# A transformer layer on one core: the start, the weight loads, the drain and the queries' projection moved

## The chip, the cores and the metric

The kernel runs on 1 core of one Trainium2 chip. The metric is the time of one execution on the device, in microseconds. The kernel before took 1108.02 us (median of 3 runs, 1107.98 to 1108.72).

## The reference

The input x is [32, 256, 128] float32: 32 batches of 256 tokens with 128 features. A condition c [32, 128] gives six modulation rows per batch.

```
mod = silu(c) @ wmod                        # 6 rows of 128 per batch: sa, ca, ga, sb, cb, gb
ga, gb = sign(g) * max(|g|, 0.25)
h = layernorm(x) * (1 + ca) + sa
q, k, v = h @ W.T + b                       # reshaped (not transposed) to 16 heads x 256 x 8
qk = where(|window| 128, q @ k.T, 0) / sqrt(8);  att = softmax(qk) @ v
x = x + ga * att
h = layernorm(x) * (1 + cb) + sb
gate = softmax(h @ w_gate.T), top 2 of 8 experts
x = x + gb * sum over the two experts of gate_e * (gelu(h @ W1_e + b1_e) @ W2_e + b2_e)
```

## The kernel before, in words

The program has one instruction stream per engine (TensorE, DVE, ScalarE, GpSimd, and SP, which only issues DMAs); every order between them is a semaphore written out by hand. On one engine, an instruction that waits holds up all that follows it in that stream. There is no planner: the order inside a slot is the order of the code.

It has four stages.

Setup. SP loads the weights (w_nat), the biases, c_in and wmod_sb, then x; GpSimd clears k_diag and q_pack and builds constants; silu(c) is computed (c_exp, siluT); TensorE makes the modulation columns in pB (L1362) and the modulation rows in pS1 (L1366); then comes the first chunk: layernorm (normalise), transposes (tokens), modulation (modulate), projection of keys and queries (project, L1390), bias copy (flatten, L1210).

Attention. The 32 batches are 16 chunks of 2 batches. A chunk has 8 slots, and one slot treats one group of 4 heads: 128 slots, and 15 more that let the pipeline run out. In slot G TensorE computes the scores of group G (scores(0) to scores(3), L1427 and L1430, into the banks pS1a and pS1b in turn), the shift by the row maximum of group G-1 (pB, L1478 and L1481), the shifted scores of group G-2 (L1442, into pS2a and pS2b in turn), the weighting of group G-3 (weigh_values, L1463) and a transposition of group G-4 (L1523). DVE takes the row maxima (maxima(0) to maxima(3), L1013) and writes nshift (L1067), which the next slot's shift needs. ScalarE copies q_shift and takes four exponentials into probs (L1257). GpSimd masks probs (L763, L765), which the weighting needs. Slot s of chunk T also carries work of other chunks, by `s`: at s 4 the tokens and values of chunk T+2, at s 5 the projection of its keys and, at the end of the slot, of its queries (`project(T + 2, 1)`), at s 5 and 6 their bias copies on ScalarE. In slots 4 and 5 weigh_values stands ahead of scores(3), in the others at the end of the slot. The projected rows take a way through DRAM: write_flat (L500), read_compact (L507), the high copy on ScalarE (round_high, L1216, keys at s 0, queries at s 2), the low copy on DVE (remainder, L868), write_image (L520), read_keys and read_queries (L528, L535, k_diag and q_pack). All of these DMAs are issued by SP in one queue, at s 6 and 7 of the chunk before and s 0 to 4.

In every fourth slot (j is the slot modulo 4) a batch is finished: at j 3 GpSimd adds the sums (head_sums, L421, L426) and makes the rows of the batch before (row_terms, L431, L436, h_rows), at s 7 behind layer_power (L681, L683); at j 0 DVE inverts the denominators (rden, L1057) and GpSimd makes x_res (result); at j 1 TensorE transposes h_rows (L1494); then come the gate, the top 2 and the place of each row, and GpSimd scatters the rows to x_expert with indirect DMAs (scatter_rows, L749).

SP also issues late_load (L563 to L568) in slots 6 to 13: for each expert 130 KB of padding rows, 256 KB of w1, 256 KB of w2, 64 KB of b2. ScalarE's exponentials of slot 2 wait until mod_rows is in DRAM.

Experts. DVE computes a table of 71 steps (entry), each a tile of 256 rows of one expert. SP loads xs (tile_load, L639), DVE copies the expert's weights to w_ring (L1140) and computes dest (L1156), TensorE multiplies (L1577, L1595), DVE adds the bias (y_sum, L1173), GpSimd scatters to y_token (L806); dest waits for the scatter of two tiles before. Between the first tile loads SP loads fin_x (16 times 256 KB) and fin_gb (twice 512 KB).

Final. Each of 16 tiles of 512 tokens adds its two rows of y_token and x_mid and is written out.

## Time and profile before

| | |
|---|---|
| timed, median of 3 | 1108.02 us |
| profiled execution | 1111.1 us |
| its span | 1109.0 us |
| mean granted TensorE clock | 0.956 |
| busy: TensorE | 987.2 us (89%) |
| busy: DVE | 720.4 us (65%) |
| busy: ScalarE | 681.8 us (61%) |
| busy: GpSimd | 695.3 us (63%) |
| DMA | 147.45 MB, mean 133 GB/s |

The busy times are sums over the span; weight loads of TensorE overlap its matmuls and are not in its line. Setup lasts to about 46 us, attention to about 745, its drain to about 780, the experts to about 1064. The profile names an instruction by its line, its output and its input; PE is TensorE, ACT is ScalarE, POOL is GpSimd, and SPq is the issue of a DMA on SP's queue.

### The profile page before, as it was taken

To read this page: it belongs to the slowest core of one execution; us is meant where nothing else is said; L and a number is where in the kernel's file an instruction comes from. 1 tells how busy PE (TensorE), PEld (TensorE's weight loads), DVE (VectorE), ACT (ScalarE), POOL (GpSimd) and SP (SyncE) were. 2 spreads that over 40 slices of the span, in tenths; PEclk is the share of its full clock that TensorE was granted. 3 is DMA by queue.
4 is the path that set the end of the run, shared out by engine and by line. 5 is a ranking of instruction groups with operands and counts; after the bars stand their busy time and mean duration, and the time that the engine had idled before them with its cause. 6 is when DMAs were issued, how large, how long until landed. Compare 5 with 4: busy or idle time off the path is not lost.

```text
span 1109.0 us, 26485 instructions
## 1 busy us (share of the span) xinstructions
PE 987.2 (89%) x7913; PEld 776.3 (70%) x7913; DVE 720.4 (65%) x2392; ACT 681.8 (61%) x1709; POOL 695.3 (63%) x972
## 2 busy tenths in 40 slices
PE   5388879999999999999999999972789999999967
PEld 2266667777777777777777777751689999988942
DVE  3365657777787777777778778756455555555525
ACT  3166757777777777777877876762346556555510
POOL 9224467777777877877877878865245555554520
PEclk9588989999999999999999999995899999999989
DMA  3779857567567576576486476111652222222148
GB/s 80 176 155 222 188 134 171 139 155 169 127 175 160 125 184 156 106 198 153 103 197 150 111 189 138 50 41 41 175 138 67 69 72 69 67 69 67 57 158 318
DMA packets 334251, 147.45 MB, mean 133 GB/s; under 512 B 212602, under 2 KB 297924, under 8 KB 334148
## 3 DMA queue, kind: packets, MB, share of 16 engines
q1 hardware_dynamic: 323012, 124.11, 47.8%
q0 software_dynamic: 8640, 17.84, 4.7%
q10 hardware_dynamic: 2496, 4.23, 1.0%
q8 instruction: 52, 0.85, 0.3%
q14 instruction: 51, 0.42, 0.1%
HBM read 80.92 MB, written 65.13 MB: 132 GB/s over the span
## 4 chain that ended last, share of the span: by engine, by line
POOL 37%; issue 31%; DMA 13%; PE 9%; SPq 4%; DVE 3%; ACT 1%; POOLq 1%; DVEq 0%; ACTq 0%
POOL x_expert L749 11%; DMA y_token<-y_out,dest 7%; POOL probs L765 6%; POOL probs L763 3%; POOL y_token L806 3%; PE pO L1595 2%; POOL o_tmp L421 2%; POOL h2f L431 2%; POOL h_rows L436 2%; DMA fin_y<-y_token 2%; POOL h2f L454 2%; POOL x_res L458 2%; POOL h2f L449 2%; DMA flats<-flat 1%; SPq L507 1%
## 5 line engine op out<-in xcount | busy, mean ns | idle before, releaser
L806 POOL DMA_INDIRECT y_token<-y_out,dest x142 | 146.5, 1032 | 142.4 <-DVE row_gate L1157 73.9
L1013 DVE TENSOR_REDUCE row_max<-pS1a 128x2 f32<-128x512 f32 x256 | 174.9, 683 | 64.2 <-PE pS1a L1430 63.1
L1013 DVE TENSOR_REDUCE row_max<-pS1b 128x2 f32<-128x512 f32 x256 | 174.4, 681 | 64.3 <-PE pS1b L1430 62.0
L763 POOL TENSOR_SCALAR_AFFINE_SELECT probs<-probs 128x512 f32<-128x512 f32 x128 | 99.2, 775 | 142.5 <-ACT probs L1257 142.1
L1257 ACT ACTIVATE probs<-pS2b 128x512 f32<-128x512 f32 x256 | 155.3, 607 | 26.0 <-PE pS2b L1442 25.8
L1257 ACT ACTIVATE probs<-pS2a 128x512 f32<-128x512 f32 x256 | 153.5, 600 | 4.5 <-DMA mod_rows<-mod_sb 4.0
L1427 PE MATMUL pS1a<-k_diag,q_pack 128*128 128x256 f32 x512 | 131.7, 339 | 21.3 <-DMA q_pack<-images 17.0
L1595 PEld LDWEIGHTS pO<-w_ring,hidT 128*128 128x128 f32 x1136 | 135.8, 192 | 16.4 <-issue 13.5
L1595 PE MATMUL pO<-w_ring,hidT 128*128 128x128 f32 x1136 | 140.9, 277 | 6.2 <-DVE y_sum L1173 6.2
L749 POOL DMA_INDIRECT x_expert<-h_rows,row_i x120 | 122.7, 1022 | 33.6 <-issue 33.6
L1463 PE MATMUL pO<-probs,v_slot 128*32 128x256 f32 x2048 | 138.9, 389 | 4.9 <-issue 4.9
L1442 PE MATMUL pS2b<-q_shift,k_diag 128*128 128x256 f32 x512 | 125.8, 327 | 6.9 <-ACT oT L1319 4.2
L1427 PEld LDWEIGHTS pS1a<-k_diag,q_pack 128*128 128x128 f32 x512 | 80.0, 194 | 67.4 <-issue 57.3
L1341 ACT ACTIVATE y_out<-y_sum,row_gate 128x128 f32<-128x128 f32 x142 | 49.2, 394 | 122.1 <-DVE y_sum L1173 122.1
L1442 PE MATMUL pS2a<-q_shift,k_diag 128*128 128x256 f32 x512 | 120.6, 317 | 2.8 <-ACT probs L1257 2.8
L1427 PE MATMUL pS1b<-k_diag,q_pack 128*128 128x256 f32 x512 | 114.1, 305 | 1.1 <-DVE row_max L1013 0.5
L1427 PEld LDWEIGHTS pS1b<-k_diag,q_pack 128*128 128x128 f32 x512 | 80.0, 193 | 22.5 <-issue 12.3
L1463 PEld LDWEIGHTS pO<-probs,v_slot 128*32 128x32 f32 x2048 | 54.0, 110 | 54.4 <-issue 19.8
L1268 ACT ACTIVATE q_shift<-pB 128x256 fp32r<-128x256 f32 x128 | 49.4, 386 | 68.9 <-PE pB L1481 68.8
L1442 PEld LDWEIGHTS pS2b<-q_shift,k_diag 128*128 128x128 f32 x512 | 80.1, 197 | 10.5 <-ACT probs L1257 5.6
L1140 DVE COPY w_ring<-experts 128x1156 f32 x71 | 54.4, 766 | 46.0 <-issue 30.6
L1442 PEld LDWEIGHTS pS2a<-q_shift,k_diag 128*128 128x128 f32 x512 | 79.8, 196 | 3.7 <-ACT probs L1257 3.3
(240 smaller groups left out, 2161.3 us busy)
## 6 DMA issues: line engine op xcount, KB each, us to landing
images<-high SPq DMA_DIRECT2D x64, 256.0 KB, 3.4
k_diag<-images SPq DMA_DIRECT2D x64, 192.0 KB
q_pack<-images SPq DMA_DIRECT2D x64, 192.0 KB
xs<-x_expert SPq DMA_DIRECT2D x71, 130.0 KB, 2.2
flats<-flat SPq DMA_DIRECT2D x32, 256.0 KB
compact<-flats SPq DMA_DIRECT2D x128, 64.0 KB, 2.6
images<-low SPq DMA_DIRECT2D x32, 256.0 KB, 2.6
fin_y<-y_token SPq DMA_DIRECT2D x16, 512.0 KB, 5.8
```

Source lines behind the costliest of these rows:

```text
L749: pool.indirect_dma_start(x_expert[:, :], bass.IndirectOffsetOnAxis(ap=row_i[:, B % RING, k, e:e + 1], axis=0), token_rows(B)[:, e, k, :], ...
L763: pool.affine_select(out=pr[:, :, P:2 * P], in_=pr[:, :, P:2 * P], compare_op=ALU.is_ge, fill=0.0, base=0, pattern=[[0, HG], [-1, P]], cha ...
L765: pool.affine_select(out=pr[:, :, 2 * P:3 * P], in_=pr[:, :, 2 * P:3 * P], compare_op=ALU.is_ge, fill=0.0, base=-1, pattern=[[0, HG], [1, P]],
L806: pool.indirect_dma_start(y_token[:, :], bass.IndirectOffsetOnAxis(ap=dest[:, (u - 1) % SU, k:k + 1], axis=0), y_out[:, (u - 1) % 2, k, :] ...
L1013: dve.tensor_reduce(row_max[:, g % 2, h, :], pS1[h % 2][:, :].rearrange("p (k j) -> p k j", k=NBLK), AX_X, ALU.max).then_inc(s_red, 1)
L1140: dve.tensor_copy(w_ring[:, r, :], experts[:, bass.ds(e, 1), :].rearrange("p o n -> p (o n)")).then_inc(s_w, 1)
L1257: act.activation(probs[:, g % 2, h, :], pS2[h % 2][:, :], ACT.Exp).then_inc(s_exp, 1)
L1268: act.activation(q_shift[:, (g - 1) % 2, :], pB[:, 0:S], ACT.Copy).then_inc(s_qscp, 1)
L1427: pe.matmul(pS1[h % 2][:, k * S:(k + 1) * S], q_pack[:, par, s, k * P:(k + 1) * P], k_diag[:, par, h, s, :], start=(k == 0), stop=False, s ...
L1442: last = pe.matmul(pS2[h % 2][:, k * S:(k + 1) * S], k_diag[:, g2 // CG, h, g2 % CG, k * P:(k + 1) * P], q_shift[:, g % 2, :], start=True, ...
L1463: last = pe.matmul(pO[SLOT * h:SLOT * h + SLOT, 0:S], v_slot[:, g3 // CG, k, g3 % CG, h, :], probs[:, (g - 3) % 2, h, k * S:(k + 1) * S], ...
L1595: last = pe.matmul(pO[:, k * E:(k + 1) * E], hidT[:, q, c, k * P:(k + 1) * P], w, start=(c == 0), stop=(c == HC - 1))
```

## The change

- Setup: the loads of the three weights and two biases are issued by ScalarE (and waited for by themselves, NLD 5); SP starts with x_in of chunk 0, then c_in, wmod_sb, x_in of chunk 1, bv_all. c_in, wmod_sb and bv_all have semaphores of their own. GpSimd does layer_power(0) between the first and second half of clear_keys(0), and layer_power(1) behind the clearing of q_pack. DVE does layer_stats(0) and layer_mean(0) first. The modulation columns are in two banks with a count each, and the modulation rows (pS1) are computed behind the projection of chunk 0.
- Chunk 0's queries: ScalarE issues the flat write, then mark_ones, then the four compact reads. The first quarter of keys and queries is read first, with the semaphore s_first; slot 0 waits for that, slot 2 for the rest.
- late_load is split. The paddings (pad_region) go to slots 1, 2, 3, 6, 7, 9, 10, 11; the weights of expert e are loaded at s 5 of chunk e + 2, ahead of write_flat of s 6.
- The order on DVE: maxima(3) and nshift stand ahead of rden; in the drain row_i and gates come at j 3 of the slot before, ahead of head_sums.
- The drain on GpSimd: the scatter of slot 128 is gone; the scatters come in slots 131, 135 and 139.
- Experts: one fin_x each goes with the two fin_gb, 14 go one by one into the loop over the later tiles; the wait for the scatters stands behind the first value_load.
- The projection of the queries is in slot 6, ahead of scores(3), its bias copy in slot 7, ahead of copy_masses and the last exponential, its flat write in slot 7 behind the keys' read_compact.

```diff
@@ -459,22 +463,17 @@
         def _(sp):
-for n, w in enumerate((wk, wq, wv)):
-    sp.dma_start(w_nat[:, n, :], w).then_inc(s_ld, 16)
-for n, b in enumerate((bk, bq)):
-    sp.dma_start(bias_nat[n:n + 1, :], b.rearrange("(o e) -> o e", o=1)).then_inc(s_ld, 16)
-sp.dma_start(bv_all[:, :], bv.rearrange("(o e) -> o e", o=1).to_broadcast([P, E])).then_inc(s_ld, 16)
-sp.wait_ge(s_pool0, 1)
-sp.dma_start(c_in[0:NB, :], cond).then_inc(s_ld, 16)
-sp.dma_start(wmod_sb[:, :, :], wmod.rearrange("k (m e) -> k m e", m=6)).then_inc(s_ld, 16)
 def load_x_at(t, par):
 load_x_at(0, 0)
+sp.wait_ge(s_pool0, 1)
+sp.dma_start(c_in[0:NB, :], cond).then_inc(s_cond, 16)
+sp.dma_start(wmod_sb[:, :, :], wmod.rearrange("k (m e) -> k m e", m=6)).then_inc(s_wmod, 16)
 load_x_at(1, 1)
+sp.dma_start(bv_all[:, :], bv.rearrange("(o e) -> o e", o=1).to_broadcast([P, E])).then_inc(s_bv, 16)
 sp.dma_start(b1_rows[:, :], b1.rearrange("x (c p) -> (x c) p", p=P)).then_inc(s_late, 16)
@@ -537,15 +536,26 @@
 write_flat(0, 0)
-write_flat(0, 1)
+read_compact(0, 0)
 store_v(0)
-read_compact(0, 0)
-read_compact(0, 1)
 write_image(0, 0)
 write_image(0, 1)
-read_keys(0, 0)
+sp.wait_ge(s_img[0], 16 * PARTS)
+sp.wait_ge(s_diag[0], 1)
+for h in range(HG):
+    sp.dma_start(k_diag[SLOT * h:SLOT * h + QROWS, 0, h, 0:GA, :].bitcast(F32).rearrange("p g i -> p (g i)"),
+                 images[0, 0, h].rearrange("d s i -> (d s) i")).then_inc(s_first, 16)
+sp.wait_ge(s_img[1], 16 * PARTS)
 sp.wait_ge(s_pool0, POOL_QZERO)
-read_queries(0, 0)
+for h in range(HG):
+    sp.dma_start(q_pack[SLOT * h:SLOT * h + QROWS, 0, 0:GA, :].bitcast(F32).rearrange("p g i -> p (g i)"),
+                 images[1, 0, h].rearrange("d s i -> (d s) i")).then_inc(s_first, 16)
+for h in range(HG):
+    sp.dma_start(k_diag[SLOT * h:SLOT * h + QROWS, 0, h, GA:CG, :].bitcast(F32).rearrange("p (a g) i -> p a (g i)", a=QUADS - 1),
+                 images[0, 1:QUADS, h].rearrange("a d s i -> (d s) a i")).then_inc(s_kd, 16)
+for h in range(HG):
+    sp.dma_start(q_pack[SLOT * h:SLOT * h + QROWS, 0, GA:CG, :].bitcast(F32).rearrange("p (a g) i -> p a (g i)", a=QUADS - 1),
+                 images[1, 1:QUADS, h].rearrange("a d s i -> (d s) a i")).then_inc(s_q, 16)
 for n in range(2):
@@ -558,10 +568,13 @@
-def late_load(e):
+def pad_region(e):
                  pad_rows[:, :, :]).then_inc(s_pad, 16)
+def late_load(e):
     sp.dma_start(experts[:, e, 0:HID], w1[e]).then_inc(s_ldx, 16)
@@ -575,8 +588,8 @@
     farther = live(T + 3, CHUNKS)
-    if isinstance(it, int) and it == 0 and 6 <= g < 6 + NE:
-        late_load(g - 6)
+    if G in (1, 2, 3, 6, 7, 9, 10, 11):
+        pad_region((1, 2, 3, 6, 7, 9, 10, 11).index(G))
     if farther and s == 1:
@@ -595,11 +608,13 @@
         store_v(T + 2)
+    if s == 5 and 2 <= T < 2 + NE:
+        late_load(T - 2)
     if ahead and s == 6:
     if ahead and s == 7:
+        read_compact(T + 2, 0)
         write_flat(T + 2, 1)
-        read_compact(T + 2, 0)
     if g % GB == 2 and live(GB * it + g // GB - 2, NB):
@@ -627,13 +642,14 @@
 sp.wait_ge(s_tab, TAB_STEPS)
-sp.wait_ge(s_sc, 16 * NB * NBLK * TOPK)
     row = sp.value_load(table[0:1, 0, bass.ds(st, 1)], min_val=0, max_val=NE * REGION - TR)
+    if isinstance(it, int) and st == 0:
+        sp.wait_ge(s_sc, 16 * NB * NBLK * TOPK)
@@ -646,13 +662,15 @@
         tile_load(1 + half, u)
-        for t in range(2 * (SU * half + u), 2 * (SU * half + u) + 2):
-            sp.dma_start(fin_x[:, t, :, :], x_mid_wide[t]).then_inc(s_fx, 16)
     sp.dma_start(fin_gb[P // 2 * half:P // 2 * half + P // 2, :, :],
                  gb_half[half, 5].unsqueeze(0).broadcast_to([P // 2, CHUNKS, E])).then_inc(s_fx, 16)
+    sp.dma_start(fin_x[:, CHUNKS - 2 + half, :, :], x_mid_wide[CHUNKS - 2 + half]).then_inc(s_fx, 16)
+assert STEPS // SU - 3 == CHUNKS - 2
 with sp.Fori(3, STEPS // SU) as it:
         tile_load(it, u)
+    sp.dma_start(fin_x[:, bass.ds(it - 3, 1), :, :].rearrange("p o a e -> p (o a) e"),
+                 x_mid_wide[bass.ds(it - 3, 1)].rearrange("o p a e -> p (o a) e")).then_inc(s_fx, 16)
 for u in range(STEPS % SU):
@@ -689,20 +707,22 @@
-def clear_keys(par):
-    for h in range(HG):
+def clear_keys(par, heads=range(HG)):
+    for h in heads:
         last = pool.memset(k_diag[:, par, h, :, :].bitcast(F32).rearrange("p g i -> p (g i)"), 0.0)
-    last.then_inc(s_diag[par], 1)
-clear_keys(0)
+    if HG - 1 in heads:
+        last.then_inc(s_diag[par], 1)
+clear_keys(0, (0, 1))
+layer_power(0)
+clear_keys(0, (2, 3))
 pool.memset(q_pack[:, 0, :, :].bitcast(F32).rearrange("p g i -> p (g i)"), 0.0).then_inc(s_pool0, 1)
-layer_power(0)
+layer_power(1)
 pool.memset(v_slot[:, :, :, :, :, :].rearrange("p a k g h d -> p (a k g h d)"), 0.0).then_inc(s_pool0, 1)
@@ -776,14 +796,15 @@
         scatter_rows(B - 4, j - 1)
-    if G == GROUPS:
-        scatter_rows(B - 4, 0)
-    if GROUPS <= G and j == 3 and live(B - 4, NB - 1):
-        for k in range(1 if B == NB else 0, NBLK):
+    if G > GROUPS and j == 3 and live(B - 4, NB - 3):
+        for k in range(NBLK):
             scatter_rows(B - 4, k)
-    if j == 3 and B - 4 == NB - 2:
+        scatter_rows(B - 3, 0)
+    if j == 3 and B - 4 >= NB - 3:
+        for k in range(1 if B - 4 == NB - 3 else NBLK, NBLK):
+            scatter_rows(B - 4, k)
         for k in range(NBLK):
-            scatter_rows(NB - 1, k)
+            scatter_rows(B - 3, k)
     if G < GROUPS:
@@ -953,6 +966,15 @@
 layer_mean(0)
+dve.wait_ge(s_act0, 1)
+step(dve.tensor_scalar(c_exp[:, :], c_exp[:, :], 1.0, None, ALU.add))
+step(dve.reciprocal(c_exp[:, :], c_exp[:, :]))
+step(dve.tensor_tensor(c_in[:, :], c_in[:, :], c_exp[:, :], ALU.mult))
+dve.wait_ge(s_ld, 16 * NLD)
+free_step(dve.tensor_copy(bias_row[:, :].rearrange("n (d c) -> n d c", d=D),
+                          bias_nat[:, :].rearrange("n (c d) -> n d c", d=D)))
+assert dve0[0] == DVE_SILU
+layer_offset(0)
...
@@ -1026,13 +1048,11 @@
         places(B - 3)
-    if j == 0 and live(B - 4, NB):
+    if G <= GROUPS and j == 0 and live(B - 4, NB):
         rows_i(B - 4, (B - 4) % RING)
         batch_offset(B - 2)
-    if j == 3 and G >= GROUPS and live(B - 1, NB):
-        head_sums(dve, B - 1)
     if live(G, GROUPS):
@@ -1052,21 +1072,26 @@
         gate_inverse(B - 3)
+    if j == 3 and G > GROUPS and live(B - 3, NB):
+        rows_i(B - 3, (B - 3) % RING)
+        gates(B - 3)
+    if j == 3 and G >= GROUPS and live(B - 1, NB):
+        head_sums(dve, B - 1)
+    if live(G, GROUPS):
+        maxima(3)
+        dve.wait_ge(s_red, HG * G + HG)
+        after(dve, s_qs, G - GB + 1)
+        after(dve, s_earg, B)
+        dve.scalar_tensor_tensor(out=nshift[:, g % GB, :, :, SHIFT].rearrange("p k h -> p h k"), in0=row_max[:, g % 2, :, :],
+                                 scalar=-1.0, in1=nfloor[:, :].unsqueeze(1).broadcast_to([P, HG, NBLK]),
+                                 op0=ALU.mult, op1=ALU.min).then_inc(s_nm, 1)
     if j == 0 and live(B - 2, NB):
             result(dve, B - 2)
-    if live(G, GROUPS):
-        maxima(3)
-        dve.wait_ge(s_red, HG * G + HG)
-        after(dve, s_qs, G - GB + 1)
-        after(dve, s_earg, B)
-        dve.scalar_tensor_tensor(out=nshift[:, g % GB, :, :, SHIFT].rearrange("p k h -> p h k"), in0=row_max[:, g % 2, :, :],
-                                 scalar=-1.0, in1=nfloor[:, :].unsqueeze(1).broadcast_to([P, HG, NBLK]),
-                                 op0=ALU.mult, op1=ALU.min).then_inc(s_nm, 1)
     if first and s == 0:
@@ -1189,7 +1214,11 @@
         def _(act):
-act.wait_ge(s_ld, 16 * NLD)
+for n, w in enumerate((wk, wq, wv)):
+    act.dma_start(w_nat[:, n, :], w).then_inc(s_ld, 16)
+for n, b in enumerate((bk, bq)):
+    act.dma_start(bias_nat[n:n + 1, :], b.rearrange("(o e) -> o e", o=1)).then_inc(s_ld, 16)
+act.wait_ge(s_cond, 16)
 act.activation(c_exp[:, :], c_in[:, :], ACT.Exp, scale=-1.0).then_inc(s_act0, 1)
@@ -1222,13 +1251,20 @@
-act.wait_ge(s_one, 1)
-mark_ones(act, 0)
 normalise(0, 0, range(NT))
-act.wait_ge(s_dve0, DVE_COLUMNS)
+act.wait_ge(s_dve0, DVE_FIRST_COLUMNS)
 modulate(0)
     flatten(0, n)
+act.wait_ge(s_flat[1], 1)
+act.dma_start(flats[1].rearrange("(h d) c x -> (d c) h x", h=HG), flat[:, 1, :, :]).then_inc(s_fw[1], 16)
+act.wait_ge(s_one, 1)
+mark_ones(act, 0)
+act.wait_ge(s_fw[1], 16)
+for a in range(QUADS):
+    rows = slice(HG * D * a, HG * D * a + HG * D)
+    act.dma_start(compact[rows, 1, :, :, :].rearrange("p c g r -> p c (g r)"),
+                  flats[1][:, :, GA * R * a:GA * R * a + GA * R]).then_inc(s_cin[1], 16)
 normalise(1, 1, range(NT))
@@ -1301,8 +1337,8 @@
         round_high(T + 1, s // 2)
-    if ahead and s in (5, 6):
-        flatten(T + 2, s - 5)
+    if ahead and s in (5, 7):
+        flatten(T + 2, s // 6)
     if live(G - 4, GROUPS) and j == 3 and G < GROUPS:
...
@@ -1394,6 +1427,10 @@
     project(0, n)
+for half in range(2):
+    last = pe.matmul(pS1[half][0:NB, 0:3 * E], siluT[:, :], wmod_sb[:, 3 * half:3 * half + 3, :].rearrange("k m e -> k (m e)"),
+                     start=True, stop=True)
+last.then_inc(s_pe0, 1)
 values(0, pS2[0])
@@ -1417,7 +1454,10 @@
     def scores(h):
-        if s == 0 and h == 0:
+        if G == 0 and h == 0:
+            pe.wait_ge(s_first, 16 * 2 * HG)
+            pe.wait_ge(s_ones[0], 16 * HG)
+        if s == (GA if T == 0 else 0) and h == 0:
             pe.wait_ge(s_kd, 16 * HG * (T + 1))
@@ -1538,8 +1578,8 @@
         tokens(T + 2)
-    if ahead and s == 5:
-        project(T + 2, 0)
+    if ahead and s in (5, 6):
+        project(T + 2, s - 5)
     if s in (4, 5):
@@ -1548,8 +1588,6 @@
         values(T + 2, pP[1])
-    if ahead and s == 5:
-        project(T + 2, 1)
     if s not in (4, 5):
...
```

## Rows read from the trace of the kernel before

**Rows 1.** Windows: busy us (instructions) of PE, PEld, DVE, ACT, POOL; clock, DMA share, GB/s.

```profile
426.00:442.00 16.00, 15.90 (x138) 12.40 (x136) 12.33 (x46) 10.86 (x28) 10.76 (x18) 1.00 0.89 237
```

**Rows 2.** Timeline of DVE, nshift: start us, us, instruction; four of 128.

```profile
135.57 0.17 DVE L1067 SCALAR_TENSOR_TENSOR nshift<-row_max,nfloor 128x8 fp32r<-128x8 f32 x1
...
187.02 0.17 DVE L1067 SCALAR_TENSOR_TENSOR nshift<-row_max,nfloor 128x8 fp32r<-128x8 f32 x1
...
400.40 0.17 DVE L1067 SCALAR_TENSOR_TENSOR nshift<-row_max,nfloor 128x8 fp32r<-128x8 f32 x1
...
442.99 0.17 DVE L1067 SCALAR_TENSOR_TENSOR nshift<-row_max,nfloor 128x8 fp32r<-128x8 f32 x1
```

**Rows 3.** Waits of TensorE, 160 to 700 us: total us, times, longest.

```profile
PE pB L1478 <- DVE nshift L1067: 13.1, 13, 1.1
```

**Rows 4.** Timeline of the start; in brackets idle before and its releaser.

```profile
8.84 2.52 ACTq L410 DMA_DIRECT2D k_diag<-ones_k  x4
...
29.03 1.08 ACT L1216 CAST high<-compact 128x512 fp32r<-128x512 f32 x1 [0.94 <-DMA compact<-flats]
...
46.14 0.77 PE L1427 MATMUL pS1a<-k_diag,q_pack 128*128 128x256 f32 x2 [17.03 <-DMA q_pack<-images]
...
61.05 0.60 ACT L1257 ACTIVATE probs<-pS2a 128x512 f32<-128x512 f32 x1 [3.98 <-DMA mod_rows<-mod_sb]
```

**Rows 5.** Timeline of ScalarE, the high copies that waited longest after the start.

```profile
97.67 1.06 ACT L1216 CAST high<-compact 128x512 fp32r<-128x512 f32 x1 [5.45 <-DMA compact<-flats]
...
148.09 1.06 ACT L1216 CAST high<-compact 128x512 fp32r<-128x512 f32 x1 [5.64 <-DMA compact<-flats]
```

**Rows 6.** Timeline of SP's queue: k_diag and the compact behind it, two chunks.

```profile
126.11 2.21 SPq L528 DMA_DIRECT2D k_diag<-images  x4
...
142.80 6.40 SPq L507 DMA_DIRECT2D compact<-flats  x8
...
427.29 1.90 SPq L528 DMA_DIRECT2D k_diag<-images  x4
...
442.37 5.24 SPq L507 DMA_DIRECT2D compact<-flats  x8
```

**Rows 7.** Timeline of all engines, from slot 7 to slot 1.

```profile
400.99 0.64 POOL L763 TENSOR_SCALAR_AFFINE_SELECT probs<-probs 128x512 f32<-128x512 f32 x1 [0.69 <-ACT probs L1257]
...
405.27 0.35 DVE L1057 RECIPROCAL rden<-o_rows 128x32 f32<-128x32 f32 x1 [1.35 <-POOL o_rows L426]
405.29 0.60 ACT L1257 ACTIVATE probs<-pS2b 128x512 f32<-128x512 f32 x1
...
406.01 0.72 POOL L436 TENSOR_TENSOR h_rows<-h2f,cs_all 128x256 f32<-128x256 f32 x1
...
407.86 0.38 PE L1494 MATMUL pO<-ident,h_rows 128*128 128x128 f32 x2
```

**Rows 8.** Timeline: a bias copy on ScalarE; TensorE in a chunk without projections.

```profile
436.88 0.70 ACT L1210 ACTIVATE flat<-pPb,bias_dc 128x512 f32<-128x512 f32 x1
437.45 0.61 ACT L1257 ACTIVATE probs<-pS2b 128x512 f32<-128x512 f32 x1
...
719.90 0.39 PE L1478 MATMUL pB<-q_pack,ident_r 128*128 128x256 f32 x1 [0.40 <-DVE nshift L1067]
```

**Rows 9.** Timeline of the drain: GpSimd's scatter and TensorE's last weighting.

```profile
746.65 0.97 POOL L749 DMA_INDIRECT x_expert<-h_rows,row_i  x1 [4.00 <-issue]
...
748.96 1.51 PE L1463 MATMUL pO<-probs,v_slot 128*32 128x256 f32 x12 [4.87 <-issue]
```

**Rows 10.** Timeline of DVE: y_sum of steps 1, 12, 40, and a dest that waited.

```profile
790.25 0.42 DVE L1173 TENSOR_TENSOR y_sum<-pO,w_ring 128x256 f32<-128x256 f32 x1 [0.30 <-PE pO L1595]
...
803.18 0.16 DVE L1156 TENSOR_TENSOR dest<-parts,xs 128x2 int32<-128x2 f32 x1 [3.56 <-DMA y_token<-y_out,dest]
...
838.42 0.42 DVE L1173 TENSOR_TENSOR y_sum<-pO,w_ring 128x256 f32<-128x256 f32 x1
...
944.61 0.42 DVE L1173 TENSOR_TENSOR y_sum<-pO,w_ring 128x256 f32<-128x256 f32 x1
```

56 lines of the change are left out of this document (24 added, 32 removed).

## The prediction

> **What bounds the kernel now.** I read the busy table in windows first, to see which engine fills each stage. In the attention stage TensorE fills 15.90 of 16.00 us of a late stretch of a chunk, with the DMA engines at 0.89 and 237 GB/s [rows 1]: matmul work fills the time there, and only its waits can be won back. Then the starts of DVE's nshift instruction, one per slot, as a metronome: a steady chunk of eight slots takes 442.99 - 400.40 = 42.6 us, and chunk 2 took 187.02 - 135.57 = 51.5 [rows 2]. Then the list of waits: between 160 and 700 us TensorE waits for DVE's nshift 13 times, once a chunk, 1.1 us at most, 13.1 us in total [rows 3]. Last the timeline around each spot that the change touches: the start [rows 4], ScalarE waiting for a DMA [rows 5], the SP queue [rows 6], the crossing from slot 0 to slot 1 [rows 7], the drain of attention [rows 9] and the first expert steps [rows 10]. The final stage (from about 1064 us) is not touched.
>
> All sums are made on the profiled execution, 1111.1 us (span 1109.0 and 2.1 around it). The timed median is 1108.0, 3.1 lower; I take the change off 1111.1 and the 3.1 off the result.
>
> **The start.** The first scores run at 46.14, after 17.03 us of waiting for q_pack [rows 4]. Afterwards they need only a quarter of the keys and queries; but these still pass ScalarE's high copy, which runs at 29.03 and waited 0.94 us for compact [rows 4]. ScalarE now also issues the query's flat write, the four writes of ones later in its order, and four compact reads. Four such issues took 2.52 us [rows 4], so the reads take about 2.5 more. The modulation can start some 5 us earlier (small loads on another queue, x first, the 384-column products behind the first projection), and the new issues with the wait between them use that up: I put the key's high copy at about 28.2. The first scores come at about 39, 7 us sooner. That is not 7 us of time: the third slot's exponentials wait for mod_rows, and this ended a wait of 3.98 us at 61.05 [rows 4]. On SP that write stands behind the rest of the keys and queries, the flats, compact and v_slot, the same bytes as before plus eight issues of some 0.45 us. It starts 1 to 2 us sooner with the images. I take -1.5 (bounds: -7 if mod_rows lands as much earlier as the scores, +2 if the extra issues push it back).
>
> **Weights and padding out of slots 6 to 13.** ScalarE waited 5.45 us at 97.67 and 5.64 us at 148.09 for compact [rows 5]. In both cases late_load's four DMAs stood in front of the flat write in SP's queue. At 97.67 two of them did, and the queue was also late from the start: SP serves the slots only after the mod_rows wait, and three paddings now stand there. One late_load costs 1.6 us there [rows 6], a padding by its bytes 0.3; so compact lands 2 x 1.6 - 3 x 0.3 = 2.3 us earlier against ScalarE, and 3.2 of the 5.45 us stay: -2.3 (0 to -5.45). At 148.09 the queue is then on time; chunk 2 took 51.5 us and not 42.6 [rows 2], 8.9 too long. Paddings in slots 9 to 11 keep a little: -8.0 (-9 to -2).
>
> **What the weights cost where they go.** Slot 5 of chunks 2 to 9 now issues 576 KB in front of the key's flat write (slot 6), and the scalar engine's high copy in slot 0 hangs on it. Upper bound from the rate: 576 KB at 237 GB/s [rows 1] is 2.4 us. Nearest row: with a late_load and padding (706 KB) between, k_diag's issue to compact's took 142.80 - 126.11 = 16.7 us, without 442.37 - 427.29 = 15.1 [rows 6]: 1.6 us, or 1.3 for 576 KB. I take 1.9. Slack: the last exponential of slot 0 ended at 405.89 [rows 7], and TensorE needs it behind the transposes of h_rows, which after the change run at 407.3 (below): 1.4 us. So 0.5 us a chunk, eight chunks: +4.0 (0 to +34; the upper end is the whole wait of 5.64 of rows 5 less 1.4, eight times).
>
> By the Trainium skill (DMA: Bandwidth & Descriptors, "Anatomy of one DMA") the variable part of a transfer is its bytes over 436 GB/s, fitted there for GpSimd's path. By that, an estimate, 576 KB would add 1.3 us, the 4.0 would be zero and the result 1085. The trace's own rate with many short rows in flight is 237 GB/s, so I don't rest on it.
>
> **The order on DVE.** In slot 0, DVE waits 1.35 us for o_rows before rden (405.27), and the last maxima and nshift stand behind it; this is the once-a-chunk stall of rows 3. Moved behind nshift, that wait holds no scores. What is late next is GpSimd itself. Its chain starts with probs at 400.99 (it waited for ScalarE's last exponential) and runs without a pause to h_rows at 406.01 + 0.72 = 406.73 [rows 7]. TensorE transposed h_rows at 407.86; 1.11 us earlier is 406.75, just at the limit.
>
> **The queries' projection.** Two effects. First, its bias copy moves from slot 6 to slot 7 on ScalarE, in front of the masses and the last exponential. It lasts 0.70 us, with the next instruction 0.57 us behind its start (436.88 to 437.45) [rows 8]. ScalarE has no pause there, so the last exponential, and with it GpSimd's chain, slips by 0.57: h_rows at 407.30, the transposes 0.56 earlier than before and not 1.11. Second, slot 5 has nothing left between its last scores and the next slot's shift matmul, which needs nshift. Where chunks without a projection show this, TensorE waits 0.40 us [rows 8]. So a chunk gains 0.56 and loses 0.40: 0.16, times 13 = -2.1 (-14 if neither bites, +5 if all of the 1.11 is eaten). TensorE's own work is the same. The flat write of the queries goes behind the key's compact reads in SP's queue; its high copy comes two slots later (slot 2) and has several microseconds in hand. Behind it on SP stand x_in, x_res and the key's images, whose low part waits for DVE's slot 1 anyway: nothing.
>
> **The drain.** GpSimd's scatter of slot 128 stood in front of the last masking of probs. Its second DMA came after 4.00 us of idle at 746.65, and TensorE's last weighting at 748.96 waited 4.87 [rows 9]. The scatters go behind, to slots 131, 135 and 139, where GpSimd is idle for long and which row_i and gates now reach earlier. Twelve of them then end before the table does. The small DVE work ahead of head_sums saves about another 0.6. -5.5 (-0.6 if the 4.00 us falls on GpSimd in front of the masking again, -7).
>
> **Expert steps.** From the first to the twelfth y_sum 838.42 - 790.25 = 48.2 us; the later pace is (944.61 - 838.42) / 28 = 3.79, so 41.7 were due: 6.5 lost, with DVE waiting 3.56 us for a y_token scatter at 803.18 [rows 10]. 5.2 MB of fin_x and fin_gb were loaded there, 1.6 MB remain, 3.7 MB go one by one between later steps. In proportion 2.0 of the 6.5 remain; for the 14 single loads I take 1.0 (0 to 4.6, the same price per byte). -3.5 (-6.5 to +0.1).
>
> Sum: -1.5 - 2.3 - 8.0 + 4.0 - 2.1 - 5.5 - 3.5 = -18.9. 1111.1 - 18.9 - 3.1 = **1089 us**.
>
> **Rivals.**
> 1. GpSimd doesn't take the stall over and the weights are hidden. The chunk gains 1.11 - 0.40 = 0.71, 7.2 us more over 13, and the +4.0 goes: 1078. For it: h_rows at 406.73 fits without the slip. Against: ScalarE's slot 7 has no pause.
> 2. The stalls at 97 and 148 us are the serial chain flat, compact, high itself and not the weights. Both stay: 8.0 + 2.3 less, 1099. For it: row 142.80 is only 1.6 us later than the steady one. Against: steady chunks have the same chain and no such wait.
> 3. Slower. Each weight load stalls ScalarE at slot 0 as the one before 148.09 did: 5.64 - 1.4 = 4.2 us instead of 0.5, eight times, 30 us more: 1119. It decides from 22.9 / 8 = 2.9 us a chunk, that is, compact landing 4.3 us later. For it: one load did come with that wait. Against: SP was late there from earlier loads.
> 4. The 4.00 us idle of GpSimd comes back in front of the masking: 1094, inside the forecast's own range.
>
> **Chances.** Forecast with 4 (1083 to 1096) 0.52, rival 1 0.18, rival 2 0.17, rival 3 0.11, 0.02 beyond. The bounds 1074 and 1103 take in rivals 1 and 2 and leave out 3 and the best ends of 1. A difference of 0.2% (2.2 us) is about what can be told from none. Slower by more than that comes from rival 3 and mild forms of it, 0.11; within it 0.03; faster 0.86.
>
> **What would show it.** First scores near 39 and the wait for mod_rows ending near 59.5; no ScalarE wait over 1 us for compact at slot 16, about 3 at slot 8. In a steady chunk: TensorE's 1.1 us wait for nshift gone from slot 1, a wait for h_rows of about half a microsecond there, a new one of 0.4 for nshift at the start of slot 6, chunk length near 42.4. ScalarE's high in slot 0 of chunks 2 to 9 waiting about 2 us, of chunks 10 to 13 not. The last weighting some 5 us closer to the last nshift; the first twelve y_sum in about 44 us. Chunks 2 to 9 over 45 us would make the forecast wrong upwards, under 41.6 downwards.

## The result and the profile after

The changed kernel is slower: 1117.55 us median against 1108.03 for the kernel before in the same session, ratio 1.0096 (95% interval 1.0078 to 1.0113). The forecast was 1089, its range 1074 to 1103. The profiled execution has a span of 1115.1 us, before 1109.0, so the traces differ by 6.1 us where the medians differ by 9.5.

The table cuts both traces at the starts of DVE's nshift (one per slot, counted from 1) and of y_sum (one per expert step). Each cell is a difference of two such starts, in us, the first one counted from the start of the span. The last column is a version found below (x6: the weights in slot 3, the projection and the start as before).

| stretch | before | after | x6 |
|---|---|---|---|
| to nshift 3 | 63.3 | 70.3 | 61.6 |
| nshift 3 to 17 | 80.1 | 72.7 | 75.6 |
| 17 to 25 (chunk 2) | 49.4 | 42.7 | 42.0 |
| 25 to 89 (eight chunks, in which the late weights land) | 341.2 | 357.6 | 339.0 |
| 89 to 113 (three chunks, no weights) | 126.4 | 128.0 | 126.5 |
| 113 to 128 | 73.7 | 74.4 | 75.2 |
| nshift 128 to y_sum 1 (drain) | 56.2 | 50.9 | 51.1 |
| y_sum 1 to 12 | 48.2 | 45.6 | 45.2 |
| y_sum 12 to 71 | 223.2 | 226.0 | 225.6 |

The time came back in the stall of chunk 2, the early slots, the drain and the first expert steps. It went elsewhere: 7 us at the start, 16.4 in the chunks that load weights, 2.8 in the later expert steps.

DVE's timeline of the changed kernel, nshift (start us, us), answers to [rows 2]:

```profile
143.01 0.40 DVE L1086 SCALAR_TENSOR_TENSOR nshift<-row_max,nfloor 128x8 fp32r<-128x8 f32 x1
...
185.66 0.41 DVE L1086 SCALAR_TENSOR_TENSOR nshift<-row_max,nfloor 128x8 fp32r<-128x8 f32 x1
...
407.48 0.41 DVE L1086 SCALAR_TENSOR_TENSOR nshift<-row_max,nfloor 128x8 fp32r<-128x8 f32 x1
...
453.31 0.41 DVE L1086 SCALAR_TENSOR_TENSOR nshift<-row_max,nfloor 128x8 fp32r<-128x8 f32 x1
```

Chunk 2 lasts 42.65 us (143.01 to 185.66), free of its stall. But the chunk at 407.48 lasts 45.83, where the one in [rows 2] lasted 42.6.

The waits of TensorE from 160 to 700 us (total us, times, longest), as in [rows 3]:

```profile
PE pO L1534 <- ACT oT L1355: 19.5, 9, 3.1
PE pB L1518 <- DVE nshift L1086: 6.3, 17, 0.5
```

and the one of ScalarE that stands behind the first of them:

```profile
ACT high L1245 <- DMA compact<-flats: 27.0, 11, 3.8
```

The wait for nshift is halved, from 13.1 to 6.3, and never exceeds 0.5. In its place stands one that was not there before: the transposes of slot 1 wait 19.5 us for oT, a copy of ScalarE, and ScalarE waits 27.0 us for compact (9.2 in the kernel before).

The start of the changed kernel, all engines (in brackets the idle time before and what ended it), beside [rows 4]:

```profile
6.60 3.54 POOL L712 MEMSET k_diag<- 128x2048 f32 x2
6.68 5.28 DVE L974 COPY bias_row<-bias_nat 2x128 f32<-2x128 f32 x1
10.09 1.79 POOL L719 MEMSET q_pack<- 128x2048 f32 x1
...
34.04 2.07 ACT L1245 CAST high<-compact 128x512 fp32r<-128x512 f32 x2
...
43.83 0.77 PE L1467 MATMUL pS1a<-k_diag,q_pack 128*128 128x256 f32 x2 [7.75 <-DMA q_pack<-images]
...
62.56 3.37 SPq L567 DMA_DIRECT2D mod_rows<-mod_sb  x1
...
67.45 0.60 ACT L1293 ACTIVATE probs<-pS2a 128x512 f32<-128x512 f32 x1 [7.49 <-DMA mod_rows<-mod_sb]
```

The first scores run 2.3 us sooner than in [rows 4] (43.83, not 46.14). The high copy, though, is 5 us later (34.04, not 29.03), and the third slot's exponentials 6.4 us later (67.45, not 61.05). DVE's copy of two partitions takes 5.28 us and ends (11.96) just behind the end of GpSimd's clearing of q_pack (11.88). Of the table's first row, 61.6 for x6 against 63.3 for the kernel before has no edit behind it, as both have the same start; the last section says what differs.

### The profile page after: what moved, and what is told of

The parts are those of the page before. It is cut to its first block, busy times and chain, and to the rows that moved or that the text cites. A ratio compares the mean times of both kernels' runs of the same rounds, so it can differ in the third digit from the quotient of the medians.

```text
span 1115.1 us, 26524 instructions
## 1 busy us (share of the span) xinstructions
PE 989.6 (89%) x7913; PEld 777.9 (70%) x7913; DVE 724.5 (65%) x2392; ACT 680.8 (61%) x1709; POOL 696.9 (62%) x972
## 4 chain that ended last, share of the span: by engine, by line
POOL 35%; issue 31%; DMA 14%; PE 7%; DVE 5%; SPq 4%; ACT 1%; POOLq 1%; DVEq 1%; ACTq 1%
POOL x_expert L769 10%; DMA y_token<-y_out,dest 8%; POOL probs L785 6%; POOL probs L783 4%; POOL y_token L827 3%; DMA flats<-flat 2%; POOL o_tmp L425 2%; DMA fin_y<-y_token 2%; POOL h2f L458 2%; POOL h2f L435 2%; POOL h_rows L440 2%; POOL x_res L462 2%; POOL h2f L453 1%; SPq L493 1%; PE pO L1633 1%
## 5 line engine op out<-in xcount | busy, mean ns | idle before, releaser
L783 POOL TENSOR_SCALAR_AFFINE_SELECT probs<-probs 128x512 f32<-128x512 f32 x128 | 97.9, 765 | 155.1 <-ACT probs L1293 154.9
L1467 PE MATMUL pS1a<-k_diag,q_pack 128*128 128x256 f32 x512 | 127.0, 330 | 14.4 <-DMA q_pack<-images 7.8
L1467 PE MATMUL pS1b<-k_diag,q_pack 128*128 128x256 f32 x512 | 119.5, 316 | 1.8 <-DVE row_max L1035 1.3
L785 POOL TENSOR_SCALAR_AFFINE_SELECT probs<-probs 128x512 f32<-128x512 f32 x128 | 81.0, 633 | 0.0
```

Source lines behind the costliest of these rows:

```text
L783: pool.affine_select(out=pr[:, :, P:2 * P], in_=pr[:, :, P:2 * P], compare_op=ALU.is_ge, fill=0.0, base=0, pattern=[[0, HG], [-1, P]], cha ...
L785: pool.affine_select(out=pr[:, :, 2 * P:3 * P], in_=pr[:, :, 2 * P:3 * P], compare_op=ALU.is_ge, fill=0.0, base=-1, pattern=[[0, HG], [1, P]],
L1467: pe.matmul(pS1[h % 2][:, k * S:(k + 1) * S], q_pack[:, par, s, k * P:(k + 1) * P], k_diag[:, par, h, s, :], start=(k == 0), stop=False, s ...
```

## The experiments

Each was timed in five rounds beside the kernel before. The interval of one ratio is 0.16 to 0.35% to either side, so a difference between two experiments under 3 us says little by its time, and there the traces decide. Medians within one group of four compare directly; across groups the ratios do, and 0.1% is 1.1 us.

### x1 to x4: one part of the change undone at a time

x1, weights in slot 3:
```
+ if s == 3 and 2 <= T < 2 + NE: late_load(T - 2)   # ahead of load_v
- if s == 5 and 2 <= T < 2 + NE: late_load(T - 2)
```


> The changed kernel with one edit: the expert weights of chunks 2 to 9 are issued in slot 3, ahead of v_slot, where SP and the DMA engines idle for some 4 us (in the chunk of the kernel before that starts at 400.4, SP issued nothing from 413.0 to 419.6 and the DMA share was 0.01 and 0.00 from 416 to 420), and not in slot 5 ahead of the flat write of the keys. Theory A (place in SP's queue: 576 KB ahead of the flat write make compact and ScalarE's high copy of slot 0 late, and that is the 18 us by which nshift 24 to 112 took longer): about 1117.5 - 17 = 1100.5, chunks of 42.6 us throughout. Rival B (not the place but the bytes: 4.6 MB beside the traffic of the attention cost the same wherever they go): no change, 1117. Rival C (the stretch is longer because of the queries' projection or the order on DVE): no change either, and the waits for the high copy stay.

Measured: 1101.21 us, ratio 0.9933 (0.9908 to 0.9958). Nshift 25 to 89 took 341.5 us, not 357.6. Theory A holds and B falls: the same bytes in another place cost nothing.

x2, weights and padding in slots 6 to 13 again:
```
- if G in (1, 2, 3, 6, 7, 9, 10, 11): pad_region(...)
- if s == 5 and 2 <= T < 2 + NE: late_load(T - 2)
+ if isinstance(it, int) and it == 0 and 6 <= g < 6 + NE: late_load(g - 6)   # with the padding as its first DMA
```


> The changed kernel with the padding and the weights together in slots 6 to 13 again, as before the change. Theory A: nshift 24 to 112 goes back to 467.6 us (-18), and the stall in chunk 2 comes back (+6.8), the one of slot 8 too (+2): about 1117.5 - 18 + 8.8 = 1108. Rival C (projection or DVE order is the cause): the stall comes back and nothing is won: 1126. If the stalls at 97 and 148 us were not the weights (rival 2 of the prediction): about 1100.

Measured: 1110.83, ratio 1.0017 (1.0001 to 1.0033). Nshift 3 to 17 takes 80.4 us and not 72.7, 17 to 25 takes 45.7 and not 42.7, 25 to 89 takes 344.1. So the weights and padding did make the early stalls, 10.7 us of them, and rival 2 of the prediction falls.

x3, the start as before (initial loads, first flat writes and reads, the order on GpSimd, DVE and TensorE up to the first slot; every part of the diff ahead of the slots is undone; its core):
```
- act: w_nat, bias_nat loads; flats[1] write, mark_ones, compact[1] reads behind the bias copies
+ sp: all loads, write_flat(0, 0), write_flat(0, 1), store_v(0), read_compact(0, 0), read_compact(0, 1)
+ act: mark_ones(act, 0) ahead of normalise(0, ...)
- pool: clear_keys(0, (0, 1)); layer_power(0); clear_keys(0, (2, 3))
+ pool: clear_keys(0); q_pack; layer_power(0)
```

> The changed kernel with the start as before the change: SP issues all first loads, both flat writes and both compact reads, keys and queries are read whole, the order on GpSimd and DVE is the old one. The third slot's nshift stood at 70.33 in the changed kernel and at 63.33 in the kernel before. Theory S (the start costs these 7 us, since mod_rows lands at 67.4 and not at 60.97): about 1117.5 - 6.5 = 1111. Rival (the 7 us are absorbed by the stall of the first chunk, which was 7.4 us shorter in the changed kernel between the third and the seventeenth nshift): no change, 1117 to 1118.

Measured: 1106.64, ratio 0.9976 (0.9955 to 0.9996), against 1.0096 for the changed kernel: 1.2% or 13 us faster (10.9 by the medians). Theory S holds: the traces show its 6.5 us (6.6 between the spans 1115.1 and 1108.5, 6.0 of it by the third nshift). Where the other 4 to 7 us of the times arise, no trace shows.

x4, the queries' projection back in slot 5:
```
- if ahead and s in (5, 6): project(T + 2, s - 5)
+ if ahead and s == 5: project(T + 2, 0)    # and project(T + 2, 1) at its old place
- if ahead and s in (5, 7): flatten(T + 2, s // 6)
+ if ahead and s in (5, 6): flatten(T + 2, s - 5)
- read_compact(T + 2, 0); write_flat(T + 2, 1)
+ write_flat(T + 2, 1); read_compact(T + 2, 0)
```


> The changed kernel with the queries' projection in slot 5 again, its bias copy in slot 6, its flat write ahead of the compact read of the keys. My prediction put this part at a loss of 0.40 us (wait for nshift at slot 6) and 0.57 us (the last exponential of slot 7), of 13 chunks each. Theory A: these are small and the rest of the longer chunks is the weights: undone, 0 to 1 us a chunk faster, 1105 to 1117; I expect 1114. If the projection were the main cause (rival C): 1100. If it in fact helps (the key's compact no longer stands behind the query's flat write): 1119 to 1125.

Measured: 1112.48, ratio 1.0038 (1.0018 to 1.0057), 5 to 6 us faster than the changed kernel. The projection is not the main cause. In the three chunks without weights it costs 0.5 us each (126.6 against 128.0). The rest of x4's trace is no measure: it is of its slowest execution (1120.22).

How the weights cost what they do is seen by laying the same chunk side by side. First SP, ScalarE and TensorE in the changed kernel, timeline:

```profile
438.04 0.50 SPq L578 DMA_DIRECT2D experts<-in_L_ffn_W_dram  x1
438.58 0.45 SPq L579 DMA_DIRECT2D experts<-in_L_ffn_W_dram  x1
439.07 1.07 SPq L581 DMA_DIRECT2D experts<-in_L_ffn_b_dram  x1
...
440.67 2.13 SPq L633 DMA_DIRECT2D ga_all<-mod_rows  x1
442.90 1.28 SPq L499 DMA_DIRECT2D flats<-flat  x1
...
451.54 2.56 SPq L506 DMA_DIRECT2D compact<-flats  x4
...
455.96 1.06 ACT L1245 CAST high<-compact 128x512 fp32r<-128x512 f32 x1 [3.13 <-DMA compact<-flats]
...
457.42 0.36 ACT L1355 COPY oT<-pO 128x256 f32<-128x256 f32 x1
457.83 0.44 PE L1534 MATMUL pO<-ident,h_rows 128*128 128x128 f32 x2 [2.43 <-ACT oT L1355]
```

and in x1:

```profile
426.57 0.48 SPq L633 DMA_DIRECT2D ga_all<-mod_rows  x1
427.15 0.38 SPq L499 DMA_DIRECT2D flats<-flat  x1
437.49 2.55 SPq L506 DMA_DIRECT2D compact<-flats  x4
...
441.87 1.11 ACT L1245 CAST high<-compact 128x512 fp32r<-128x512 f32 x1 [0.62 <-DMA compact<-flats]
...
444.66 0.41 PE L1534 MATMUL pO<-ident,h_rows 128*128 128x128 f32 x2 [0.85 <-POOL h_rows L440]
```

From compact's issue to the high copy it is 4.4 us in both (455.96 - 451.54, 441.87 - 437.49). So the copy's wait, 3.13 instead of 0.62, measures how late compact is issued: 2.5 us in this chunk. Two things hold up SP ahead of it. The three weight issues take 2.0 us, and the two small issues behind them are slower: ga_all and flats take 2.13 and 1.28 us, in x1 0.48 and 0.38, another 2.5 us. Not all of these 4.6 us reach compact, since SP waits there for flats to land, and that wait is shorter (8.6 us from issue to issue, 451.54 - 442.90, and in x1 10.3). ScalarE is in order, so its last exponential and oT stand behind the copy, and TensorE waits 2.43 us for oT, where in x1 it waits 0.85 for h_rows.

This is one chunk of eight. Over nshift 25 to 89 (eight chunks) the waits add up as follows, first the changed kernel, then x1:

```profile
PE pO L1534 <- ACT oT L1355: 18.8, 8, 3.1
PE pB L1518 <- DVE nshift L1086: 3.1, 8, 0.4
ACT high L1245 <- DMA compact<-flats: 24.4, 8, 3.8
```

```profile
PE pO L1534 <- POOL h_rows L440: 5.9, 7, 0.9
PE pB L1518 <- DVE nshift L1086: 5.3, 16, 0.4
PE pO L1534 <- ACT oT L1355: 0.8, 1, 0.8
ACT high L1245 <- DMA compact<-flats: 7.0, 8, 1.4
```

The high copy waits 2.2 us a chunk more ((24.4 - 7.0) / 8), and TensorE at the crossing to slot 1 waits 1.5 us more ((18.8 - 6.7) / 8). But waiting is only half of the loss. The windows of the same stretch (columns as in [rows 1], so the first figure behind the comma is TensorE's busy time, and the third from the end its granted clock), the changed kernel and a part of it, then x1:

```profile
185.66:543.27 357.61, 334.04 (x3000) 255.68 (x2996) 261.91 (x865) 261.19 (x641) 267.06 (x401) 0.97 0.69 158
458.40:461.80 3.40, 3.40 (x21) 2.63 (x23) 1.73 (x4) 2.69 (x9) 2.47 (x4) 0.50 0.70 144
```

```profile
185.60:527.13 341.53, 325.97 (x3000) 249.60 (x2996) 264.27 (x864) 261.00 (x641) 264.68 (x401) 1.00 0.70 165
```

Of the 16.1 us, 8.0 are more idle time of TensorE (23.6 instead of 15.6: the 12.1 of the crossing, less 4.1 by shorter waits elsewhere), and 8.1 are more busy time for the same 3000 products. In five of the eight chunks the granted clock stood at 0.50 (the level of 1.2 GHz) for some microseconds around or just behind the wait for oT: these chunks have TensorE busy for 42.1 to 43.2 us, the other three for 40.7 to 40.8 at 1.00. In x1 it is 1.00 through all eight. The length of the wait alone does not tell when the clock falls: it fell after a wait of 2.24 us and not after one of 2.59. In the trace of x4, whose weights stand in slot 5 too, it fell in all eight chunks. So a chunk lost 2.0 us on average, 1.0 by waiting and 1.0 by the clock; by the ratios the whole is 1.6% or 18 us.

### x5 to x8: parts of the change on top of the repaired weights

x5 is x1 and x4 together; x6 is x5 with the start of x3; x7 and x8 undo one part of x6 each.

> x1 (weights in slot 3) and x4 (queries' projection, bias copy and flat write as before) together. The trace of x4 shows the last chunks, which carry no weights (nshift 88 to 112), in 126.6 us, the changed kernel and x1 in 128.0 and 128.4: 0.5 us a chunk lost by the later projection. Theory Q (this loss is in every one of the 13 chunks, whatever the weights do): 1101.2 - 7 = 1094. Rival (the 5 us of x4 came from the meeting of flat write and weights, which x1 removed already): 1101.

Measured: 1099.2, ratio 0.9904 (0.9873 to 0.9936): 3 us under x1 and not 7. In nshift 25 to 89 it is 3.9 us shorter than x1 (337.6 against 341.5), in 89 to 113 it is 1.8 shorter, and it gives back about 4.5 in nshift 3 to 17 and 113 to 128. So the loss of 0.5 us a chunk is real in steady chunks, and theory Q's "every one of the 13 chunks" is too much.

> x5 with the start as before the change too. Theory S (the new start alone puts all later work back, by the third slot 6 us, and nothing absorbs it): x5 - 6.5 to x5 - 10, with x5 at 1094: 1084 to 1088. Rival (part of what x3 won came from the weights meeting the flat write differently): x5 - 3 or less, over 1091.

Measured: 1089.39, ratio 0.9816 (0.9792 to 0.9839): 9.8 us under x5. Theory S again, now with no stall of weights in the way. Between the two traces it is 7.2 us.

x7:
```
+ if j == 0 and live(B - 2, NB):
+     dve.wait_ge(s_f2, B - 1)
+     dve.reciprocal(rden[...], o_rows[...]).then_inc(s_den, 1)
  if live(G, GROUPS):
      maxima(3)
...
- if j == 0 and live(B - 2, NB):
-     dve.wait_ge(s_f2, B - 1)
-     dve.reciprocal(rden[...], o_rows[...]).then_inc(s_den, 1)
```


> x6 with the order on DVE in slot 0 as before: the reciprocal rden, with its wait for o_rows, ahead of the last maxima and nshift. The prediction gave the new order 1.11 us a chunk, less 0.57 for the slip of the last exponential, which the projection moved back takes away again: so 1.1 us a chunk, 14 us in all, should be lost here, x6 + 14. Rival (GpSimd's h_rows takes the place of nshift as what TensorE waits for at the crossing to slot 1, as the 126.6 us of x4 against 126.4 before suggest): x6 + 0 to 3.

Measured: 1093.15, ratio 0.9865 (0.9837 to 0.9894): 3.8 us slower than x6 by the medians, with intervals that just overlap, and not 14. A steady chunk takes 42.6 us in x7 and 42.0 in x6 (nshift 17 to 25), so the order is worth 0.6 us there. The waits of TensorE between 160 and 640 us say why. First x7, then x6:

```profile
PE pB L1490 <- DVE nshift L1079: 12.3, 11, 1.1
```

```profile
PE pO L1506 <- ACT oT L1331: 6.1, 6, 1.7
PE pB L1490 <- DVE nshift L1073: 1.9, 7, 0.3
PE pS1b L1439 <- DVE row_max L1022: 1.5, 7, 0.2
PE pO L1506 <- POOL h_rows L436: 1.3, 5, 0.3
```

Of the 12.3 us, 10.8 come back as four smaller waits, oT above all. The rival is near in size (0 to 3 forecast), though it named the wrong successor: ScalarE's oT more than GpSimd's h_rows.

x8:
```
+ for t in range(2 * (SU * half + u), 2 * (SU * half + u) + 2): sp.dma_start(fin_x[:, t, :, :], x_mid_wide[t])
- sp.dma_start(fin_x[:, bass.ds(it - 3, 1), :, :] ..., x_mid_wide[bass.ds(it - 3, 1)] ...)
- if isinstance(it, int) and st == 0: sp.wait_ge(s_sc, 16 * NB * NBLK * TOPK)   # behind value_load
+ sp.wait_ge(s_sc, 16 * NB * NBLK * TOPK)                                      # ahead of it
```

> x6 with the loads of the final stage (fin_x) ahead of the first expert steps and the wait for the scatters as before. The prediction gave the change here -3.5 us; the traces show the first 11 steps 2.6 us shorter and the other 59 2.8 us longer. If the single loads cost what they save: x6 + 0 (within 1 us). By the prediction: x6 + 3.5.

Measured: 1091.7, ratio 0.9837 (0.9809 to 0.9865), 2.3 us over x6 with the intervals overlapping. The traces say the other way: from first to last y_sum x8 takes 269.8 us, x6 270.8. So this part is worth nothing that I can show.

### x9 to x12: what is slow in the new start

x9:
```
+ pool.wait_ge(s_dve0, DVE_SILU)
  clear_keys(0, (2, 3))
```


> x5 (new start, weights in slot 3, projection back) with one wait more: GpSimd clears the last two heads of k_diag and q_pack only when DVE has written bias_row. In the traces of the new start DVE's copy of two partitions to bias_row begins at 6.75 and lasts 5.3 us, and it ends where GpSimd's clearing of q_pack ends (11.98); the same copy took 0.47 us in the old start. Theory M (a copy of DVE stands still while GpSimd clears memory): the copy takes under 0.6 us, the modulation, the first scores and the third nshift come some 4 us earlier, 1099.2 - 4 = 1095. Rival (the copy waits for its bias loads, which land late on ScalarE's queue): it still ends near 12, and the time is 1099. Second rival (the early part moves, but mod_rows sets the third slot and stays): 1098.

x10:
```
  read_compact(0, 0); store_v(0)
+ sp.wait_ge(s_dve0, DVE_ROWS)
+ sp.dma_start(mod_rows, mod_sb[:, :, :]).then_inc(s_mod, 16)   # from behind load_v(0, 0)
  write_image(0, 0)
```


> x5 with the write of mod_rows on SP ahead of the first images and not behind v_slot. Its data are ready at 26.8 (last product on DVE), but it is issued at 62.6 in the new start, and the exponentials of the third slot wait for its landing at 67.4; at 54.1 in the old one. Theory W (this wait is what makes the new start 7 to 10 us slower: x5 1099.2, x6 1089.4): the wait goes, the third nshift comes 5 to 7 us earlier, 1093. Rival (compact and v_slot of the same queue set the slots anyway): 1098 or more.

x11 has both, x12 is x6 with the edit of x10.

> x9 and x10 together. If M and W both hold and add up: 1099.2 - 4 - 6 = 1089. If the loss of the new start lies elsewhere: over 1095.

> x6 (old start, weights in slot 3, projection back, 1089.4) with mod_rows early. Theory W: in the old start too the exponentials of the third slot wait for mod_rows until about 59; without that 2 to 4 us less, and SP is some 4 us ahead at slot 8: 1085. Rival (as in x10): 1089.

Measured: x9 1092.64 (0.9855, 0.9831 to 0.9879), x10 1096.13 (0.9878, 0.9856 to 0.9901), x11 1088.35 (0.9813, 0.9793 to 0.9834), x12 1090.26 (0.9827, 0.9801 to 0.9853). The timeline of x9, where the bias loads come by the same queue as in the changed kernel:

```profile
6.85 0.26 DVE L975 COPY bias_row<-bias_nat 2x128 f32<-2x128 f32 x1
7.18 3.55 POOL L712 MEMSET k_diag<- 128x2048 f32 x2 [0.33 <-DVE bias_row L975]
...
39.07 0.77 PE L1468 MATMUL pS1a<-k_diag,q_pack 128*128 128x256 f32 x2 [7.08 <-DMA q_pack<-images]
```

The copy takes 0.26 us once no clearing runs beside it, and the first scores come 4.8 us sooner than in x5 (43.84). Theory M is shown, and the rival of the late loads is out, for the copy now ends at 7.11. The ratio falls by 0.5% against x5, 5 to 7 us.

Theory W carries only part of what I put on it. In x10 the wait for mod_rows is gone and the third nshift comes 6.8 us sooner (63.35, x5 70.19), but nshift 3 to 17 then takes 79.0 us instead of 74.4, so 2.2 us are left. In x12 it comes 2.8 us sooner than in x6, and the median does not move. x11 did come out where M and W together put it (1089), 4.3 us under x9 by the medians, but its trace is 1.1 us longer than that of x9. So the early mod_rows is worth 0 to 4 us, not 6. What else holds the slots: on SP the first images, then flats, compact and v_slot of the second chunk stand at the same times in x10 as in x5 (compact at 52.54 and 52.04). That this queue is the limit there fits the times, but no run isolates it.

### x13 to x16: what was still open

x13, on x11:
```
  sp:  write_flat(0, 0)
+      write_flat(0, 1)
       read_compact(0, 0)
+      read_compact(0, 1)
  act: modulate(0)
+      mark_ones(act, 0)
       flatten(0, 0); flatten(0, 1)
-      dma flats[1]; mark_ones(act, 0); dma compact[1] x4
```

> x11 (new start with both repairs, 1088.35) with the flat write and the compact reads of the queries on SP again, and ScalarE's four writes of ones ahead of its bias copies. In x11 ScalarE issues these from 16.8 to 22.6 and normalises the second chunk only then, so that the key's high copy runs at 29.31 although the key's compact was issued by 20.2. Theory I (ScalarE's own issues delay the images in the new start): high near 25, the first images near 26 instead of 30.4, the first nshift near 40 and not 43.7, the time 1088.4 - 2 to - 4, since the second chunk's compact and v_slot take part of it: 1085. Rival (the images wait for the compact's landing, not for ScalarE): high stays at 29, 1088.

Measured: 1085.01, ratio 0.9777 (0.9749 to 0.9804), the fastest of all, 2.2% or 25 us below the kernel before by the ratio, 3.2% below the changed one, and 0.4% below x11 with intervals that just overlap. The timeline of ScalarE in x11, then of ScalarE and TensorE in x13:

```profile
19.83 2.75 ACTq L1267 DMA_DIRECT2D compact<-flats  x4
...
22.68 1.65 ACT L1252 ACTIVATE xn<-x_in,mean_off,rstd 128x128 f32<-128x128 f32 x4 [5.97 <-issue]
...
29.31 2.08 ACT L1246 CAST high<-compact 128x512 fp32r<-128x512 f32 x2
```

```profile
23.19 1.09 ACT L1248 CAST high<-compact 128x512 fp32r<-128x512 f32 x1
...
33.96 0.76 PE L1463 MATMUL pS1a<-k_diag,q_pack 128*128 128x256 f32 x2 [9.64 <-DMA q_pack<-images]
```

Theory I holds: the second chunk's normalising (xn) starts at 16.85 instead of 22.68, the high copy moves from 29.31 to 23.19, the first scores from 39.34 to 33.96.

x14, on x13:
```
+ for half in range(2): pe.matmul(pS1[half][0:NB, 0:3 * E], siluT, wmod_sb[...])
  tokens(0); project(0, 0); project(0, 1)
- for half in range(2): pe.matmul(pS1[half][0:NB, 0:3 * E], siluT, wmod_sb[...])
```

> x13 with the four 384-column products (their order is part of the new start) ahead of the first projection again. In the new start the two 512-column products of the key's projection took 2.08 us at a granted clock of 1.00 in 12 to 22 us, in the old start 1.13 at the same granted clock. If these wide products ahead of the projection are what makes it fast (TensorE otherwise had little to do), the key's bias copy comes 0 to 1 us later at most and the time stays within 1 us of x13. Rival (they stand in the way, as the change assumes): 1.5 to 3 us later, x13 + 2.

Measured: 1088.27 (0.9796, 0.9774 to 0.9817). The first scores come 3.0 us later than in x13 (36.95), as the rival has it, while the times can't be told apart. The trace speaks for the products' place in the new start. What the expectation says of a clock of 1.00 does not hold; the last section has it.

x15, on x6:
```
  s == 3: sp.dma_start(w2), sp.dma_start(b2)
- s == 3: sp.dma_start(experts[:, T - 2, 0:HID], w1[T - 2])
+ s == 5: sp.dma_start(experts[:, T - 2, 0:HID], w1[T - 2])
```

> x6 (1089.4) with the first of the three parts of each expert's weights (256 of 576 KB, one of three issues) in slot 5, in front of the flat write again, and the other two in slot 3. All of it in slot 5 cost 16.1 us on chunks 2 to 9 (x1 against the changed kernel, 2.0 a chunk). Theory L (a threshold: ScalarE's high copy has about 1.4 us in hand in slot 0, the delay of the compact grows with bytes and issues): 256 KB delay it by 1.0 to 1.4 us and cost nearly nothing, 1090 to 1093. Rival (each byte ahead of the flat write costs the same): 16.1 x 256 / 576 = 7.2, 1096.5.

Measured: 1093.07 (0.9855, 0.9821 to 0.989), 0.4% over x6, give or take 0.4%, which holds both 0 and 7 us. In the trace nshift 25 to 89 takes 340.0 us against 339.0 for x6, so 1.0 us and not 7.2. The trace speaks for room into which the first 256 KB fit, the times don't settle it.

x16, on x6, the drain as before:
```
+ if G == GROUPS: scatter_rows(B - 4, 0)
- if G <= GROUPS and j == 0 and live(B - 4, NB): rows_i, gates of B - 4   # and of B - 3 at j == 3 behind
+ if j == 0 and live(B - 4, NB): rows_i, gates of B - 4
+ if j == 3 and G >= GROUPS: head_sums(dve, B - 1)   # ahead of the maxima, not behind
```

> x6 with the drain of attention as before: the scatter of slot 128 in front of the last masking, row_i and gates in slots 4k, head_sums of DVE ahead of the maxima. The prediction gave this part -5.5 us; the trace of the changed kernel shows the stretch from the last nshift to the first y_sum 5.2 us shorter. If it is this edit and reaches the end: 1089.4 + 5.3 = 1094.7. Rival (the expert steps take up what the drain leaves, since they wait for the same scatters): 1089 to 1091.

Measured: 1097.25 (0.9872, 0.9847 to 0.9898), 0.56% or 6 us over x6. From the last nshift to the first y_sum 55.3 us against 51.1; nshift 113 to 128 takes 2.1 us more, but that stretch also differs by 2.4 between kernels with the same drain (x1 74.3, x5 76.7). The gain of the drain reaches the end.

## Why the prediction was wrong, step by step

**The start: predicted -1.5, measured +10 to +13 by the times and +7 by the traces (x6 against x5, x3).** The step that failed puts the key's high copy at 28.2. It came at 34.04. Two terms were missing.
- "The modulation can start some 5 us earlier" overlooked that GpSimd's clearing now runs beside DVE's small copies: 5.0 us, shown by x9. In the kernel before DVE does nothing from 0.96 to 8.45 us but wait, while GpSimd clears, so its trace showed no such meeting, and I gave the new one a price of nothing without bounding it.
- The issues on ScalarE were counted as instructions (2.5 us for the four reads) and not as what they hold up: the second chunk's normalising waits 5.97 us behind them in x11, and the key's high copy stands behind that second chunk. x13 gave 6.1 us there.

I had then argued that the scores' time hardly counts, because mod_rows sets the third slot. The runs don't bear that out: mod_rows is worth 0 to 4 us (x10, x11, x12), while x9 and x13, which bring the first scores 4.8 and 5.4 us sooner, gave 5 to 7 and about 4 us. The upper bound of +2 was wrong for the same reason; it priced the issues alone.

The Trainium skill ("SBUF — State Buffer", "Who interferes with whom") has DVE and GpSimd share a port pair, which DVE needs in its two-port modes (a copy can enter them) and which goes to one of the two whole, not in parts. The traces agree in kind: 5.28 us against 0.26 for one copy. The lock is there said to last for one instruction; here the copy stood still over three clearings in a row (6.60 to 11.88).

**Weights and padding out of slots 6 to 13: predicted -2.3 and -8.0, right in sum.** With the old start (x6) nshift 3 to 17 is 4.5 us shorter and chunk 2 is 7.4 shorter, 11.9 against 10.3; 0.6 a chunk of that is the order on DVE (x7). Part of the stall was the clock here too: in the kernel before, TensorE was busy 43.7 us from nshift 17 to 25 at a granted clock of 0.93, and 41.1 us in a steady chunk at 1.00. The wait at slot 16 fell from 5.64 [rows 5] to 0.81, at slot 8 from 5.45 to 2.45.

**The weights in slot 5: predicted +4.0, measured +16.1 (x1).** This is the term that failed most. Its mechanism was the one that I had written down, ScalarE's high copy in slot 0 with TensorE behind it. Three sizes in it were wrong.
- The lateness was taken as 1.9 us and was 2.2 on average (2.5 in the chunk shown), since I counted the bytes and not the small issues that are slow behind the weights. The kernel before had them: x_res and ga_all behind a late_load took 2.04 and 2.50 us, in a steady chunk 0.45 and 0.50 (at 390.69 and 391.19).
- The slack was taken as 1.4 us and was 0.7 (2.2 less the 1.5 that TensorE waits longer at slot 1). It was read off one chunk as the room behind the last exponential, but the transposes need oT, which stands behind it, and in several chunks of the kernel before the high copy already waited for compact (9.2 us in 9 waits).
- The clock was not in the sum at all, so a microsecond of waiting was priced at a microsecond. It cost as much again: 8.1 of the 16.1 us.

SP's queue in the kernel before, behind the late_load ahead of [rows 5]'s second wait:

```profile
133.66 2.04 SPq L616 DMA_DIRECT2D x_res<-in_L_attn_x_dram  x1
135.74 2.50 SPq L618 DMA_DIRECT2D ga_all<-mod_rows  x1
```

So eight chunks give 8 x (2.2 - 0.7) = 12, less 4.1 by shorter waits elsewhere, plus 8.1 by the clock: 16.1, where I had 8 x (1.9 - 1.4) = 4. A difference of two nearly equal estimates carries the error of both. Rival 3 had this mechanism and the sign, with 4.2 us a chunk (measured 2.0) and 0.11 of the chance. That its 1119 lies next to the measured 1117.6 is luck: it priced the weights at twice what they cost, and it had none of the loss at the start. Its break-even of 2.9 was not reached: without that loss the changed kernel would have been no slower than before (x3, 0.9976).

By the Trainium skill ("DMA: Bandwidth & Descriptors", "Anatomy of one DMA") 576 KB would have added an estimated 1.3 us and the term would have been zero. The traces do not bear that out: the high copy waited 2.2 us a chunk longer.

**DVE's order and the projection: predicted -2.1, measured about 0.** The order on DVE alone gives 3.8 us (x7, by medians whose intervals overlap). Predicted was 1.11 us a chunk if nothing took its place; oT and h_rows took most of it. The later projection costs: 0.5 us a chunk where nothing covers it (128.0 against 126.6 for three chunks), and 3 to 6 us in all (x1 to x5, after to x4). Its two waits are where the prediction had them, in the changed kernel's timeline of a chunk without weights:

```profile
614.87 0.39 PE L1518 MATMUL pB<-q_pack,ident_r 128*128 128x256 f32 x1 [0.39 <-DVE nshift L1086]
...
631.53 0.41 PE L1534 MATMUL pO<-ident,h_rows 128*128 128x128 f32 x2 [0.81 <-POOL h_rows L440]
```

0.39 for the 0.40 forecast at slot 6, and 0.81 for "about half a microsecond" at slot 1. That excess of 0.3 turns the gain of 0.16 a chunk into a loss of about 0.1, which the steady chunks show (42.7 us, before 42.6).

**The drain: predicted -5.5, right** (5.2 in the trace, 6 by x16). GpSimd's masking runs ahead of the scatters, and rival 4's idle time stands behind it at 760.90, where it holds nobody:

```profile
754.82 0.63 POOL L785 TENSOR_SCALAR_AFFINE_SELECT probs<-probs 128x512 f32<-128x512 f32 x1
...
755.85 1.93 PE L1503 MATMUL pO<-probs,v_slot 128*32 128x256 f32 x16
756.66 1.11 POOL L769 DMA_INDIRECT x_expert<-h_rows,row_i  x1 [0.20 <-issue]
760.90 0.97 POOL L769 DMA_INDIRECT x_expert<-h_rows,row_i  x1 [3.13 <-issue]
```

**Expert steps: predicted -3.5, measured about 0.** The first stretch gained 2.6 us, where I had 4.5. The single loads cost 2.8, where I took 1.0 from a range of 0 to 4.6. Moved bytes cost nearly what they had cost.

Summed with what was measured, as +10 - 11.9 + 16.1 + 0 - 5.2 + 0 = +9.0, the terms make the 9.5 us of the medians; with the 7 us that the traces give the start, +6.0 for their 6.1. The other terms are from traces in both sums, so only the second is of one kind. The range (up to 1103) left out rival 3 and gave the start no room above +2; with the start's true cost in it even the forecast's own case would have ended near 1101.

## What to carry to other kernels

Price an edit that puts a DMA ahead of another in one queue by what the later one releases, and read its slack from the last instruction that the bottleneck needs, in several rounds of the loop. The same holds for the clock: look whether the granted clock falls around the stalls that the trace already has, for the stalls of the weights cost twice their idle time here. When lateness and slack are both a microsecond or two, the difference is a guess, and the remedy is a place where queue and DMA engines idle: here two slots earlier was worth 16 us. Work that is pulled forward on one engine can land beside another engine's long clearing, and DMA issues given to a compute engine delay everything behind them in its program; here they put the key's high copy back by 5.0 and 6.1 us.

## What the runs showed of the hardware

- A DVE copy of 2 x 128 elements took 5.28 us beside three GpSimd clearings in a row, and 0.26 us with none beside it (x9). In the kernel before it took 0.47, from 10.18 to 10.65, with a clearing beside it until 10.57.
- The issue of a small DMA on SP (ga_all) took 1.79 to 2.66 us in the eight chunks where 576 KB of weights had been issued just before, and 0.48 us without.
- After waits of 2.2 to 3.1 us TensorE's granted clock stood at 0.50 in five of eight chunks of the changed kernel, and the same 3000 products took 8.1 us more.
- The two 512-column products of the key's first projection took 2.07 or 2.08 us in thirteen of the traces (2.07 in the changed kernel, 2.08 in the kernel before) and 1.12 or 1.13 in five (x6, x7, x12, x14, x16). The windows print a granted clock of 1.00 from 17 to 22 us in the changed kernel, in the kernel before and in x6, but this is no reading where the trace has no clock record yet. The first record, at 1.00, stands at 21.5 us in the changed kernel, 21.8 in the kernel before, 16.6 in x6 and 14.6 in x14. In all thirteen the products start ahead of it and in all five behind it, so the 2.07 us is the level of 1.2 GHz and the 1.13 that of 2.4 GHz. The kernel before and x6 do the same work up to there and differ by 5 us in when the clock rose, so the order of the wide products does not decide it alone; this fits the 1.7 us by which x6 is ahead at the third nshift.
